# The sum of the last key block of an attention tile: added by GpSimd or by TensorE

### Which function is being tuned?

```
def _lofi(x, Wl_q, Wl_kv, Wl_proj, bl_proj):
    q = (x.reshape(Bx, N, C) @ Wl_q).reshape(Bx, N, L_HEADS, HEAD_DIM).transpose(0, 2, 1, 3)
    xp = x.reshape(Bx, Hx // WS, WS, Wx // WS, WS, C).mean(axis=(2, 4))
    kv = (xp.reshape(Bx, M, C) @ Wl_kv).reshape(Bx, M, 2, L_HEADS, HEAD_DIM)
    ...
    attn = jnp.einsum('bhnd,bhmd->bhnm', q, k) * SCALE
    attn = jax.nn.softmax(attn, axis=-1)
    out = jnp.einsum('bhnm,bhmd->bhnd', attn, v)
```

### Which lines change?

GpSimd adds block 17 as well, with a second `tensor_tensor` behind that of block 16; the semaphore that counts the adds goes up to 9 in each tile and not to 8; the fold holds the products over `prob_sum` alone.

```diff
         def adds_through(t, pair):
-            return (PAIRS - 1) * t + max(pair, 1)
+            return PAIRS * t + max(pair, 1) + (pair == JOINED)
...
             def fold_last():
-                pe.wait_ge(adds_done, (PAIRS - 1) * (TILES - 1) + LAST_ADDED - 1)
+                pe.wait_ge(adds_done, PAIRS * (TILES - 1) + LAST_ADDED - 1)
...
             def fold(t):
                 n = fold_turn(t)
                 pe.wait_ge(drained, n - SCORE_BANKS + 1)
-                sum_quarters(score_ps[:, n % SCORE_BANKS, 0:QUARTER], slot(t, KB - 1), True, False)
-                pe.wait_ge(adds_done, (PAIRS - 1) * (t + 1))
-                sum_quarters(score_ps[:, n % SCORE_BANKS, 0:QUARTER], prob_sum[:, t % 2, :], False, True).then_inc(filled, 1)
+                pe.wait_ge(adds_done, PAIRS * (t + 1))
+                sum_quarters(score_ps[:, n % SCORE_BANKS, 0:QUARTER], prob_sum[:, t % 2, :], True, True).then_inc(filled, 1)
...
                 if pair > 1:
-                    pool.wait_ge(adds_done, (PAIRS - 1) * t + pair - 1)
+                    pool.wait_ge(adds_done, PAIRS * t + pair - 1)
...
                 nc.gpsimd.tensor_tensor(whole, first, slot(t, 2 * pair), ALU.add).then_inc(adds_done, 1)
+                if pair == JOINED:
+                    pool.wait_ge(adds_done, PAIRS * t + pair)
+                    nc.gpsimd.tensor_tensor(whole, whole, slot(t, 2 * pair + 1), ALU.add).then_inc(adds_done, 1)
```

### Where does the old version spend its time?

How to read it: one execution, slowest core, us unless ns; L and a number is a source line. 1 busy time by engine, 2 the same in 40 slices (tenths; PEclk the granted TensorE clock), 3 DMA queues, 4 the chain that set the end, 5 groups by cost and what they waited for, 6 DMA issues and landing times. The chain is left out here.

```text
span 1691.3 us, 52764 instructions; the slowest of 8 cores (579.5 to 1691.3 us)
## 1 busy us (share of the span) xinstructions
PE 1519.5 (90%) x23218; PEld 818.3 (48%) x23218; DVE 1410.9 (83%) x1499; ACT 1232.4 (73%) x2226; POOL 1372.4 (81%) x667
## 2 busy tenths in 40 slices
PE   0189888899999999999999999999999999988558
PEld 0056533365544554545665544456655444442238
DVE  6778787899999999998999989999899999880294
ACT  1278366688888888888878878888788888777542
POOL 2255336899999999999999999999999999889420
PEclk9999988999999999999999999999999999998789
DMA  9757347789999999999899999989899989888486
GB/s 289 258 158 222 91 97 154 155 176 192 186 190 195 188 188 189 191 199 187 184 185 190 199 185 187 189 185 200 183 193 193 188 182 192 190 183 182 113 234 145
DMA packets 108342, 312.43 MB, mean 185 GB/s; under 512 B 50666, under 2 KB 58186, under 8 KB 106986
## 3 DMA queue, kind: packets, MB, share of 16 engines
q0 software_dynamic: 40896, 223.36, 66.5%
q1 hardware_dynamic: 66986, 84.74, 17.7%
q10 hardware_dynamic: 224, 0.88, 0.1%
HBM read 57.80 MB, written 25.88 MB: 49 GB/s over the span
## 5 line engine op out<-in xcount | busy, mean ns | idle before, releaser
L1385 DVE TENSOR_REDUCE part_max<-max_ps 128x1 f32<-128x1024 f32 x945 | 1117.5, 1216 | 117.7 <-PE max_ps L1158 110.4
L1254 ACT ACTIVATE probs<-score_ps 128x512 f32<-128x512 f32 x1944 | 1044.6, 598 | 217.2 <-PE score_ps L1173 212.9
L1321 POOL TENSOR_TENSOR prob_sum<-prob_sum,probs 128x1536 f32<-128x1536 f32 x247 | 960.8, 3890 | 11.1 <-DMA probs<-probs 5.3
L1173 PE MATMUL score_ps<-q_ring,k_ring 98*32 98x512 f16 x7776 | 672.9, 382 | 15.3 <-DMA q_ring<-maxima 13.6
L1158 PE MATMUL max_ps<-k_ring,q_ring 96*32 96x512 f16 (+1 forms) x8400 | 594.1, 360 | 11.5 <-PEq L606 5.7
L1184 PE MATMUL out_ps<-probs,v_ring 128*32 128x384 f32 x5184 | 546.1, 488 | 0.1
L1173 PEld LDWEIGHTS score_ps<-q_ring,k_ring 98*32 98x32 f16 x7776 | 238.9, 96 | 313.2 <-issue 124.1
L1302 POOL DMA_DIRECT2D probs<-probs x284 | 318.6, 1166 | 57.4 <-PE out_ps L1184 55.5
L1158 PEld LDWEIGHTS max_ps<-k_ring,q_ring 96*32 96x32 f16 x8400 | 254.5, 97 | 221.7 <-issue 64.4
L1184 PEld LDWEIGHTS out_ps<-probs,v_ring 128*32 128x32 f32 x5184 | 179.3, 111 | 103.3 <-issue 3.6
L1321 POOL TENSOR_TENSOR prob_sum<-probs 128x1536 f32<-128x1536 f32 x36 | 126.8, 3522 | 30.7 <-issue 30.3
(11 more groups left out here) (155 smaller groups left out, 881.7 us busy)
## 6 DMA issues: line engine op xcount, KB each, us to landing
probs<-probs POOLq DMA_DIRECT2D x284, 768.0 KB, 7.8
x_ring<-x SPq DMA_DIRECT2D x18, 768.0 KB, 7.4
pieces<-x SPq DMA_DIRECT2D x8, 1536.0 KB, 23.4
q_ring<-q_parts SPq DMA_DIRECT2D x96, 96.0 KB, 6.2
q_parts<-q_st SPq DMA_DIRECT2D x24, 288.0 KB, 3.2
attention_out<-o_norm SPq DMA_DIRECT2D x36, 192.0 KB
att_late<-attention_out SPq DMA_DIRECT2D x4, 1152.0 KB, 19.0
xb<-x_mine SPq DMA_DIRECT2D x6, 576.0 KB, 20.8
```

What stands on the lines that cost most here:

```text
L1173: last = nc.tensor.matmul(score_ps[strip * D:(strip + 1) * D, n % SCORE_BANKS, :], k_ring[0:3 * D + 2, t // CHUNKS % 2, col:col + D], q_ri ...
L1254: nc.scalar.activation(probs[:, kb % RING, at:at + BANK], score_ps[:, n % SCORE_BANKS, :], ACT.Exp, scale=SCALE).then_inc(drained, 1)
L1321: nc.gpsimd.tensor_tensor(whole, first, slot(t, 2 * pair), ALU.add).then_inc(adds_done, 1)
L1385: nc.vector.tensor_reduce(out, src, AX.X, ALU.max).then_inc(last_read if ends_tile(g) else max_read, 1)
```

### What were the times without the change?

| | |
|---|---|
| median of 3 runs | 1694.99 us (1690.48 to 1765.53) |
| the profiled execution | 1693.12 us, span 1691.3 us on core 6 |
| spans of the even cores | 1691.1, 1690.7, 1684.8, 1691.3 us |
| spans of the odd cores | 581.9, 582.4, 579.5, 579.8 us |
| busy over the span | TensorE 90%, VectorE 83%, ScalarE 73%, GpSimd 81% |
| busy from 1000 to 1400 us | TensorE 397.2, VectorE 367.4, ScalarE 329.7, GpSimd 388.5 of 400 us; granted clock 1.00; DMA share 0.93 |

### What did the forecast say?

GpSimd, nearly as busy as TensorE, was to bound attention: 33.3 + 3.45 + about 0.8 = 37.6 us a tile, up to 39.6 with join waits. Taking 1.35 us more a tile: 1695 + 47 = 1742 us, range 1695 to 1785.

### Did it help?

Change in run time: +7.7%.

The changed kernel took 1823.61 us in the median of four runs (1822.76 to 1828.29), against 1695.62 us before. The ratio is 1.077, with a 95% interval of 1.074 to 1.080: slower by 7.7%, 128 us. In some executions the cores of one die ran at a lower granted clock and took some per cent longer; such runs are left out of every ratio and of experiment 2, while the medians of before and of experiments 1 and 3 hold one each and would fall by at most 2 us without it.

What follows compares the result with a forecast made beforehand.

Steps and rivals of the forecast that it cites:

- GpSimd's time to spare: GpSimd in each attention tile: 33.3 us of work in 36.8 us, leaving about 3.5 us free.
- the stall of TensorE at the fold: TensorE already waits at the fold for the last sum, so a later sum stalls it; no separate term given.
- TensorE's saving: Eight matrix instructions, 0.85 us, leave the fold in each of 35 tiles: 30 us at most, if TensorE alone sets pace.
- The size of the new add: One more add on GpSimd in each tile, counted as 3.45 us and placed in its gap before the next tile.
- the 0.6 us behind each add: GpSimd's adds start 4.04 us apart: 3.44 us for the add, 0.6 us for issuing a join.
- the 0.8 us that the prediction added for two joins issued back to back: On GpSimd, two joins issued in a row took 2.04 us and not 1.2, bringing a tile to 37.6 us.
- the pause ahead of a tile's first add: GpSimd's gap between tiles, 960.44 to 965.28: two joins issued, then most likely a wait for the join issued at 956.40.
- That the joins of pairs 2 and 3 go out late and the second add may wait for them: On GpSimd, two joins go out 3.45 us later; the tile's second add waits some 2 us more, or not at all.
- the 2 us that the prediction allowed for: Extra wait of a tile's second add if late joins still take 8.1 us to land; none at 5.6 us.

Runs made afterwards that it cites:

- experiment 2: Kernel before without the fold's products over block 17 and with no add in their place: 1692.44 and 1696.12 us, against 1696.61 beside it.
- experiments 1 and 3: 1: changed kernel, fold not waiting for the new add and keeping block 17's products, 1781.83 us; 3: changed kernel, four discarded product sets before the fold, 1797.71 us.

### Why was the prediction wrong?

The forecast was 1742 us, in a range of 1695 to 1785, slower by over 2% as the likeliest case; the kernel took 1823.6 us. The direction was right and the size was not: 47 us were forecast and 128 measured. Two steps failed. GpSimd's time to spare was taken too large, which alone would have left the time within the range, and the stall of TensorE at the fold was priced at nothing, though it comes back to GpSimd and closes a loop.

**The main cause of the slowdown.** GpSimd's round of adds and joins set the pace of the attention stage before the change, and the change gave it one more add in each of 35 tiles. With that add made and TensorE not waiting for it, the kernel took 1781.8 us, 5.1% over before, against 7.7% for the change: two thirds of the slowdown. The last third is a loop that the late sum closes: TensorE idles 3.4 us at the fold, goes on at half its clock, and GpSimd waits for it before the join of pair 4. With the fold moved one pair later, which cuts this loop, the changed kernel took 1779.5 us and not 1823.6.

**That TensorE's saving is worth at most 30 us, and may be nothing: right.** With the products left out and no add in their place the kernel took 1692 and 1696 us, the time of before, although TensorE was busy 692.6 of 700 us there. An engine that is busy all the time can still be one that waits for another in each round.

**The size of the new add: mis-sized.** The prediction added 3.45 us, the add by itself, and put the 0.6 us behind each add down to the issue of a join. But an add that builds on the one before it starts later than that with no issue between them as well: the new add started 4.05 us after the add of block 16 in the tile shown (983.34 to 987.39), and 4.17 us after it in the median. It moved what follows it by 3.97 us. The Trainium skill, "GPSIMD Engine Reference", section 3.1, gives about 2.6 cycles for an element of a two-input `tensor_tensor`; at its 1.2 GHz that is an estimate of 1536 x 2.6 / 1.2 = 3.3 us, near the 3.42 us of the record; the distance to the next dependent add is what a plan has to count. Another term went the other way: the 0.8 us that the prediction added for two joins issued back to back was not there, as the first add came 1.14 us after the start of the two issues (990.75 to 991.89), within the 1.2 us already counted.

**The time GpSimd had to spare: mis-sized.** The prediction worked out 33.3 us of work in a tile of 36.8 and so 3.5 us to spare, in the pause ahead of a tile's first add, which it rightly took for a wait for a join. The pause gave 1.63 us (2.77 us from the last sum to the first add before, 1.14 after). New add less pause is 3.97 - 1.63 = 2.34 us a tile, 82 us in all, nearly twice the forecast, before any other effect. That alone gives 1777 us, still within the range.

**That the joins of pairs 2 and 3 go out late and the second add may wait for them: right in kind, its price not shown.** In the changed kernel itself this wait is hidden (0.8 us in 17 tiles), because the loop holds GpSimd up for longer. With the fold one pair later the waits for joins came to 12.6 us in the same stretch, 0.7 us a tile, below the 2 us that the prediction allowed for. Issuing the two joins ahead of the new add took these waits away, and the kernel went from 1779.5 to 1763.1 us. But the gain lay between the add of block 16 and the next tile's first add (8.61 to 7.99 us), where the two issues now fill the time between dependent adds; the gaps between the other adds of a tile stayed nearly as they were, 6.5 us together and then 6.3 us.

**That a later sum stalls TensorE: said, but priced at nothing, and this took the time out of the range.** The prediction named the wait at the fold and gave it no term, as if only TensorE paid. Two things follow from it. The join of pair 4 waits for products that TensorE issues behind the fold, so the stall comes back to GpSimd: 5.81 us from the first add to that join, and 3.44 before. And the idle TensorE loses its clock: 0.50 from about 992 to 995 us in the tile shown. With four sets of products, whose result is thrown away, put in front of the fold, the clock stayed at 1.00, the join came 1.76 us earlier and the kernel took 1797.7 us, 26 us less with more work done. The Trainium skill, "TensorE: Matmul & The Clock Gate", part 1, has the array at 1.2 GHz when idle or cold and at 2.4 GHz when busy; the trace agrees, with 0.50 behind the idle time and 1.00 elsewhere. The slower clock costs time here only where something waits for the products behind the fold. With the fold moved one pair later the clock still fell (0.955 over the run, and 0.974 before), and the time was that of the kernel in which TensorE didn't wait for the new add, 1779.5 against 1781.8 us.

The costs don't simply add: by medians the new add costs 3.97 us and the pause gives 1.63, other gaps in GpSimd's round 0.8 where they show, and the loop 1.2 beyond them (41.01 against 39.86 us). The loop's wait for the join of pair 4 was 2.37 us, but it hid those other gaps, which is why cutting it gave back only half.

What stays open: with the loop cut and the waits for DMAs nearly gone, a tile still took 39.28 us, 0.8 more than the 38.5 us expected of that kernel. An add there started up to 1.2 us (median of the second add) and not 0.6 after the issue ahead of it, though the join that it needs had long landed, and no run told why.

### What carries over to other kernels?

Before work is moved from a busy engine to one that is a little less busy, find out which engine's round sets the pace. Take the moved work out altogether in one run (here that gained nothing), and add it in another with no engine of the old path waiting for it (here that cost 5%). Count an operation that builds on the one before it by the distance from start to start, not by its record. And follow a new wait around: if the stalled engine produces something that the late engine needs further on, the wait comes back, and on TensorE it comes back larger when the idle time costs it its clock.

### What did the runs show that was not expected?

- More work made the changed kernel faster: four sets of products whose result is thrown away, 2.8 us in each tile, took 26 us off (1823.6 to 1797.7 us).
- Two DMA issues moved ahead by one add cost 88 us (1823.6 to 1912.1 us) with the fold in pair 5, and gained 16 us (1779.5 to 1763.1 us) with the fold in pair 6.
- Idle times at the fold of 3.43 us and 5.1 us were followed by a granted clock of 0.50, and so was one of 2.68 us (with the add made and TensorE not waiting for it); one of 1.82 us was not.
